# Earlier routing in small groups, slots ordered by ranks of 64, one row copy per token, and scans placed between the gates

## Chip, cores, metric

One core of a Trainium2 chip runs the kernel. The metric is device time in microseconds (us); 2,048 tokens of 128 float32 numbers are processed in one launch.

## Reference

The input x is normalised over its 128 features (xn). Two branches are added to x: a recurrent block and a mixture of 16 experts.

```
def rglru(x, ..., reverse):                      # forward and backward
    x = x @ Wx + bx
    gate_x = sigmoid(x @ Wgx + bgx); gate_a = sigmoid(x @ Wga + bga)
    a = gate_a * sigmoid(a_logit)
    h = linear_scan(a, sqrt(1 - a*a) * (gate_x * x), reverse)
    return h @ Wo + bo
attn = gelu((rglru_fwd(gelu(xn)) + rglru_bwd(gelu(xn))) / 2 + xn) @ ld_W + ld_b + xn
probs = sigmoid(xn @ gate_w.T); top 2 of 16; weights = top / sum
rank  = how many earlier choices fell on the same expert; kept if rank < 320 (capacity)
ffn   = sum over the 2 choices of weight * (gelu(row @ w1[e]) @ w2[e])
out   = x + attn + ffn
```

A scan runs over sequences of 256 tokens. 16 experts of 320 slots make 5,120 slots; a slot that no token takes is a row of zeros.

## The kernel before

One Bass program, its order on every engine written out by hand, engines joined by semaphores. Tokens stand as 16 tiles of 128 rows (index j). Four chunks (index c) of four tiles serve the attention.

**Head.** SP loads x in chunks 0, 2, 3 and ACT chunk 1. DVE takes statistics (`moments`), ACT the root (`root`), DVE the reciprocal (`deviations`); `normalise` (DVE for chunks 0 and 1, ACT for 2 and 3) writes `rows`. PE transposes rows into PSUM, ACT copies them to `xn_t` (`copy_out`), PE makes the gate logits (`logits_chunk`). Products of `ones` with no use (`keep_warm`, L813) stand between these.

**Routing**, in groups of tiles (0,4), (4,12), (12,16). `choose(g)` on DVE finds the best and the second expert of each token with equality, key and maximum operations (L607 to L622) and writes `mask`. `ranks(g)` on PE adds up how many tokens before each one chose each expert, the slot's base added in. `place(g)` on DVE (L630 to L637) makes the slot numbers. POOL then scatters each tile twice, once for each choice, by indirect DMA (L337) into `slot_rows` in DRAM, rows of 129 numbers: the token and its choice number. The second copy of the row is made by POOL (L324) and ACT (L428). `slot_rows` has been filled with empty rows by one large DMA of SP (L234); `choice_rows` with zeros (L241).

**Attention.** PE `projections(c)` and `gates(c, d)` for both directions d, ACT adds biases and takes sigmoids, DVE `decays(c)` forms products, decay and its square, ACT `norms(c)` takes roots after one table load, DVE `scan(c)` multiplies and scans both directions (L685, L690). PE `outputs(c)` (L868, L870) and ACT's gelu (L478) follow. All four scans come after all four gates. Order on DVE: choose and place of groups 0 and 1, choose(2), decays(0), place(2), decays(1), the weights, decays(2), decays(3), scans 0 to 3.

**Experts**, two per pass (a pair), eight pairs, four loop turns of two. SP loads the pair's 640 slots as five tiles of `xe` (L246, L252, L253) once all scatters have landed. PE transposes them, DVE copies to `xe_t` (L703, L724, L726), PE `up` (L901), ACT gelu (L489), PE `down` (L913), DVE copies results to `ye` (L713, L714), and POOL returns five tiles by indirect DMA (L352) into `choice_rows`, by the numbers kept in `tags` (L718). `s_tags_free` lets a pair's tags be overwritten when the pair two before it has been returned.

**Tail.** DVE's sum x + xn (`acc`, L729) is used for the base. After the last return, SP and ACT load `choice_rows` back in pieces, PE and DVE add them with the weights and the result is stored.

## Time and profile before

| | us |
|---|---|
| median of 3 runs | 137.95 (137.82 to 139.93) |
| the profiled execution | 139.54 |
| its span, first to last instruction | 137.7 |
| PE busy | 117.7 |
| DVE busy | 76.1 |
| POOL busy | 75.4 |
| ACT busy | 59.5 |

The span is what the trace covers; the execution's own time is 1.84 us longer. Busy time is that of an engine's instructions with their latency, so PE's share says little about how much of its peak it uses. POOL's busy time is nearly all that of issuing indirect DMAs.

### The profile page before, as it was taken

The numbers are of one execution on the slowest core, as the hardware profiler recorded it, in microseconds if no ns is written. First come the engines' busy times: TensorE is split into PE (matmuls) and PEld (weight loads), VectorE is DVE, ScalarE is ACT, GpSimd is POOL, SyncE is SP. The second block draws the span as 40 slices with busy tenths as digits, with TensorE's granted clock in tenths as the row PEclk, the third lists the DMA queues.
The fourth block names the chain that finished last, engine by engine and source line by source line (L and its number), as shares of the span: only waits on it lengthen the run. The fifth ranks groups of instructions, "written<-read, shape, count | busy, mean of one in ns | idle before, by whom it ended". The sixth has DMA issues, their size and how long they took to land.

```text
span 137.7 us, 1965 instructions
## 1 busy us (share of the span) xinstructions
PE 117.7 (85%) x581; PEld 74.5 (54%) x581; DVE 76.1 (55%) x224; ACT 59.5 (43%) x104; POOL 75.4 (55%) x93
## 2 busy tenths in 40 slices
PE   0949899979989946664999999989969999999981
PEld 0237683533434311111688987969758777654570
DVE  4597766796899599982642633516061505110282
ACT  4037798976576945916123042140404294000031
POOL 6111137777777777830005877777777777780000
PEclk9999999999999999999599999999999999999999
DMA  3899994741211111117323827558464111112994
GB/s 111 245 397 289 321 413 159 163 164 60 62 50 46 58 48 48 58 37 185 103 94 108 255 80 253 193 158 250 139 193 135 48 57 43 36 45 60 343 360 155
DMA packets 17207, 20.73 MB, mean 151 GB/s; under 512 B 2318, under 2 KB 12688, under 8 KB 17200
## 3 DMA queue, kind: packets, MB, share of 16 engines
q1 hardware_dynamic: 9248, 10.41, 24.5%
q10 hardware_dynamic: 5648, 6.03, 14.0%
q0 software_dynamic: 2304, 4.21, 9.2%
q8 instruction: 3, 0.05, 0.2%
q14 instruction: 4, 0.03, 0.1%
HBM read 10.65 MB, written 10.52 MB: 154 GB/s over the span
## 4 chain that ended last, share of the span: by engine, by line
POOL 26%; issue 24%; DMA 17%; PE 17%; DVE 10%; POOLq 2%; ACTq 1%; ACT 0%; DVEq 0%; SPq 0%
POOL slot_rows L337 16%; POOL choice_rows L352 10%; PE ps L901 6%; DMA choice_rows<-ye,tags 6%; PE ps L913 6%; DMA back<-choice_rows 5%; DMA x<-x_d 3%; DMA xe<-slot_rows 2%; DMA slot_rows<-rows,slot 2%; PE ps L777 1%; DVE ye L713 1%; PE ps L787 1%; DVE stats L556 1%; PE ps L891 1%; DVE rows L568 1%
## 5 line engine op out<-in xcount | busy, mean ns | idle before, releaser
L352 POOL DMA_INDIRECT choice_rows<-ye,tags x40 | 39.1, 977 | 25.0 <-DVE ye L714 14.6
L337 POOL DMA_INDIRECT slot_rows<-rows,slot x32 | 31.5, 985 | 12.6 <-issue 12.6
L489 ACT ACTIVATE hid<-ps 128x640 f32<-128x640 f32 x16 | 11.3, 703 | 34.4 <-PE ps L901 34.4
L913 PE MATMUL ps<-w,hid 128*128 128x128 f32 x192 | 22.7, 275 | 0.0
L913 PEld LDWEIGHTS ps<-w,hid 128*128 128x128 f32 x192 | 22.1, 192 | 0.2 <-issue 0.2
L901 PE MATMUL ps<-xe_t,w 128*128 128x320 f32 x64 | 20.4, 465 | 2.0 <-DVE xe_t L703 1.1
L813 PE MATMUL ps<-ones 128*128 128x512 bf16 x50 | 14.5, 438 | 3.2 <-POOL ones L313 3.2
L901 PEld LDWEIGHTS ps<-xe_t,w 128*128 128x128 f32 x64 | 12.5, 206 | 6.9 <-issue 2.4
L806 PE MATMUL ps<-proj,watt 128*128 128x512 f32 x32 | 14.7, 603 | 1.2 <-DVE gate_x L655 1.1
L718 DVE COPY tags<-xe 128x5 int32<-128x5 int32 x8 | 1.5, 193 | 20.4 <-SPq L267 20.4
L806 PEld LDWEIGHTS ps<-proj,watt 128*128 128x128 f32 x32 | 5.5, 189 | 9.6 <-issue 7.0
L813 PEld LDWEIGHTS ps<-ones 128*128 128x128 bf16 x50 | 5.6, 117 | 8.9 <-POOL ones L313 3.2
L868 PE MATMUL ps<-gate_x,watt 128*128 128x512 f32 x8 | 4.5, 644 | 5.8 <-DVE gate_x L690 5.8
L528 ACT COPY acc<-ps 128x256 f32<-128x256 f32 x4 | 1.5, 372 | 18.3 <-PE ps L979 18.3
L690 DVE TENSOR_TENSOR_SCAN gate_x<-decay,ps 128x512 f32<-128x512 f32 x8 | 9.3, 1198 | 0.0
L703 DVE COPY xe_t<-ps 128x640 f32<-128x640 f32 x7 | 5.8, 824 | 6.1 <-PE ps L891 4.8
L713 DVE COPY ye<-ps 128x256 f32<-128x256 f32 x16 | 6.7, 418 | 3.8 <-PE ps L913 3.6
L797 PE MATMUL ps<-xg_t,watt 128*128 128x512 f32 x16 | 7.7, 602 | 0.1
L324 POOL COPY rows<-rows 128x512 f32<-128x512 f32 x3 | 1.8, 616 | 10.0 <-DVE rows L568 6.2
L372 ACT ACT_TABLE_LOAD x5 | 6.4, 1283 | 1.3 <-PEq L1006 1.2
L439 ACT ACTIVATE ps<-ps,cols 128x512 f32<-128x512 f32 x8 | 5.3, 661 | 3.1 <-PE ps L806 3.1
L761 DVE SCALAR_TENSOR_TENSOR acc<-back,weight,acc 128x128 f32<-128x128 f32 x8 | 2.5, 348 | 7.0 <-DMA back<-choice_rows 7.0
(99 smaller groups left out, 167.5 us busy)
## 6 DMA issues: line engine op xcount, KB each, us to landing
w<-w_d ACTq DMA_DIRECT2D x16, 256.0 KB, 3.5
slot_rows<-empty_rows SPq DMA_DIRECT2D x1, 2580.0 KB, 13.8
xe<-slot_rows SPq DMA_DIRECT2D x7, 322.5 KB, 3.7
choice_rows<-zeros SPq DMA_DIRECT2D x1, 2048.0 KB, 15.1
back<-choice_rows SPq DMA_DIRECT2D x4, 256.0 KB, 5.4
back<-choice_rows ACTq DMA_DIRECT2D x4, 256.0 KB, 5.9
x<-x_d SPq DMA_DIRECT2D x3, 256.0 KB, 5.2
choice_rows<-ye,tags POOLq DMA_INDIRECT x40
```

The lines of the kernel that those rows point to most:

```text
L337: pool.indirect_dma_start(slot_rows, bass.IndirectOffsetOnAxis(slot[:, k, j:j + 1], 0), rows[:, j, k, :], None, bounds_check=NSLOT - 1, oo ...
L352: pool.indirect_dma_start(choice_rows, bass.IndirectOffsetOnAxis(tags[:, r, n:n + 1], 0), ye[:, r, n, :], None, bounds_check=last_id, oob_ ...
L372: nc.scalar.activation(unused[:, tables[0]:tables[0] + 1], consts[:, 1:2], func)
L489: nc.scalar.activation(hid[:, o, :, o * HALF:o * HALF + CAP], ps[:, HID[o]:HID[o] + FB, 0:CAP], ACT.Gelu).then_inc(s_gelu, 1)
L690: nc.vector.tensor_tensor_scan(gate_x[:, d, way], decay[:, d, way], ps[:, b + d, there], 0.0, ALU.mult, ALU.add).then_inc(s_h, 1)
L703: nc.vector.tensor_copy(xe_t[:, r, :], xet_ps).then_inc(s_xet, 1)
L713: nc.vector.tensor_copy(ye[:, r, tiles, :], y_ps[:, full, :])
L797: mm(bank(PROJ[d]), watt[:, W_X + d, :], xg_t[:, chunk(c)], start=True, stop=True).then_inc(s_pj_ps, 1)
L806: mm(bank(GATE[2 * d + n]), watt[:, w + d, :], proj[:, d, chunk(c)], start=True, stop=True).then_inc(s_gate_ps, 1)
L813: mm(bank(b), ones[:], ones[:].unsqueeze(1).to_broadcast([P, 4, P]), start=True, stop=True)
L901: last = mm(ps[:, HID[o] + b, 0:CAP], w1[:, r, o, b * P:(b + 1) * P], xe_t[:, r, o * CAP:(o + 1) * CAP], start=True, stop=True)
L913: last = mm(ps[:, RES[o], n * P:(n + 1) * P], hid[:, o, b, n * P:(n + 1) * P], w2[:, r, o, b, :], start=(b == 0), stop=(b == FB - 1))
```

## The change

Groups become (0,2), (2,4), (4,8), (8,16); x comes in five loads. `choose` uses the VectorE instructions max and max_index (eight best values of a lane and their places). `slot_rows` is ordered by part, then expert, then rank in the part: a part is 64 ranks of all 16 experts, and there are five. The empty rows are written in five DMAs, and a scatter of tile j waits only for the parts that its ranks can reach. A row holds 130 numbers: the token, its number and its first expert; the same copy is scattered for both choices, and `keep_tags` finds out by comparing with `expert_of` which choice a slot was. An expert's five parts of 64 now come from five places, so `load_rows` issues four DMAs per pair (half of the partitions each), seven for pair 0. The first pair is worked in steps (`EARLY`): tile 0, tile 1, the rest, with results of tiles 0, 1 and 2 copied and returned one by one. In the tile that both experts share, PE now adds both experts' products into one PSUM place (the other half of the hidden rows is zero), so `results` is one copy per expert. Scan 0 stands between decays(1) and decays(2); ACT takes the roots of chunks 0 and 1 before gates 2 and 3, with table loads to Sqrt, Sigmoid and Sqrt again. The square of chunk 2 goes from DVE to ACT. Memsets of `empty_rows` go from POOL to DVE. The count and place of `keep_warm` products change.

Core of the diff:

```diff
     NC = NT // TC
-    GROUPS = [(0, 4), (4, 12), (12, 16)]
+    GROUPS = [(0, 2), (2, 4), (4, 8), (8, 16)]
+    LOADS = [(0, 2), (2, 4), (4, 8), (8, 12), (12, 16)]
...
+    HALF = 64
+    PARTS = CAP // HALF
...
+    FIRST = P + 1
+    ROW = P + 2
+    WIDE = FIRST + 8
...
+    SHARED = CAP // P
+    EARLY = [(0, 1), (1, SHARED), (SHARED, PT)]
...
+            load_x(0)
             sp.dma_start(wgate[:], w_gate).then_inc(s_wgate, 16)
-            sp.wait_ge(s_empty, 2)
-            sp.dma_start(slot_rows.rearrange("(p a n) r -> p a (n r)", p=P, n=ER),
-                         empty_rows[:].rearrange("p n r -> p (n r)").unsqueeze(1).to_broadcast(
-                             [P, NSLOT // P // ER, ER * ROW])).then_inc(s_slots_empty, 16)
+            load_x(2)
+            sp.wait_ge(s_empty, 1)
+            empty_slots(0)
+            empty_slots(1)
+            load_x(3)
+            empty_slots(2)
+            load_x(4)
+            empty_slots(3)
+            empty_slots(4)
             sp.dma_start(watt[:], w_att.rearrange("d (n f) -> d n f", f=P)).then_inc(s_wts, 16)
             sp.dma_start(cols[:], cols_in).then_inc(s_wts, 16)
-            sp.dma_start(ldb[:], ldb_in.partition_broadcast(P)).then_inc(s_wts, 16)
...
+            def load_parts(q, r, o, first, end, done):
+                tiles = slice((o * PARTS + first) // 2, (o * PARTS + end + 1) // 2)
+                half = (o * PARTS + first) % 2
+                sp.dma_start(xe[half * HALF:(half + 1) * HALF, r, tiles, :],
+                             by_expert[:, bass.ds(q * 2 + o, 1), first:end:2, :].rearrange(
+                                 "p e g r -> p (e g) r")).then_inc(done, 16)
             def load_rows(it, r):
-                q = it * 2 + r
-                sp.dma_start(xe[:, r, :, :], slot_rows[bass.ds(q * (PT * P), PT * P), :].rearrange(
-                    "(n p) r -> p n r", p=P)).then_inc(s_xe[r], 16)
+                for o in range(2):
...
             sp.wait_ge(s_sent, 16 * NT * K)
-            sp.dma_start(xe[:, 0, 0:FT, :], slot_rows[0:FT * P, :].rearrange("(n p) r -> p n r", p=P)).then_inc(s_xe_first, 16)
-            sp.dma_start(xe[:, 0, FT:PT, :], slot_rows[FT * P:PT * P, :].rearrange("(n p) r -> p n r", p=P)).then_inc(s_xe[0], 16)
...
+            pool.wait_ge(s_id, 1)
             for g, (start, end) in enumerate(GROUPS):
                 pool.wait_ge(s_slot, g + 1)
-                pool.wait_ge(s_rows2, end // TC)
                 for j in range(start, end):
+                    for i in range(2 * j, min(2 * j + 2, PARTS)):
+                        pool.wait_ge(s_slots_empty[i], 16)
                     for k in range(K):
                         pool.indirect_dma_start(slot_rows, bass.IndirectOffsetOnAxis(slot[:, k, j:j + 1], 0),
-                                                rows[:, j, k, :], None, bounds_check=NSLOT - 1,
+                                                rows[:, j, 0:ROW], None, bounds_check=NSLOT - 1,
                                                 oob_is_err=False).then_inc(s_sent, 16)
...
+            pool.wait_ge(s_tags, 1)
+            pool.wait_ge(s_y_early, 1)
+            return_tile(0, 0)
+            pool.wait_ge(s_y_early, 2)
+            return_tile(0, 1)
+            pool.wait_ge(s_y, 3)
+            pool.sem_inc(s_turn, 1)
+            return_tile(0, 2)
+            pool.wait_ge(s_y, 4)
+            pool.sem_inc(s_turn, 1)
+            for n in range(3, PT):
+                return_tile(0, n)
...
             load_table(ACT.Sqrt)
             root(0)
             root(1)
             copy_out(0)
+            normalise(1)
+            copy_out(1)
             root(2)
+            normalise(2)
             root(3)
-            normalise(2)
+            copy_out(2)
             normalise(3)
-            copy_out(1)
-            copy_out(2)
-            copy_out(3)
+            root(4)
             load_table(ACT.Gelu_apprx_tanh)
             gelu_in(0)
+            copy_out(3)
             gelu_in(1)
             gelu_in(2)
+            act.wait_ge(s_wts, 32)
+            project(0)
+            copy_out(4)
...
-            nc.scalar.activation(prob[:], best[:], ACT.Sigmoid).then_inc(s_prob, 1)
+            act.wait_ge(s_top, len(GROUPS))
+            nc.scalar.activation(prob[:], top[:, :, 0:K].rearrange("p j k -> p k j"), ACT.Sigmoid).then_inc(s_prob, 1)
+            gates(1)
             project(2)
-            gates(1)
             project(3)
+            load_table(ACT.Sqrt)
+            norms(0)
+            norms(1)
+            load_table(ACT.Sigmoid)
             gates(2)
             gates(3)
-            norms(0)
-            norms(1)
...
+            for n in range(SHARED):
+                act.wait_ge(s_up_early, n + 1)
+                nc.scalar.activation(hid[:, 0, :, n * P:(n + 1) * P], early_up_ps[n], ACT.Gelu).then_inc(s_gelu_early, 1)
+            for o in range(2):
+                lo = SHARED * P if o == 0 else HALF
+                act.wait_ge(s_up_early, SHARED + o + 1)
+                nc.scalar.activation(hid[:, o, :, lo:lo + HALF], early_half_ps[o], ACT.Gelu).then_inc(s_gelu_early, 1)
+            act.wait_ge(s_up, 6)
+            nc.scalar.activation(hid[:, 1, :, P:P + SHARED * P], ps[:, HID[1]:HID[1] + FB, 0:SHARED * P],
+                                 ACT.Gelu).then_inc(s_gelu, 2)
+            refill_first(0)
+            expert(0, 2)
...
+                then_wait(nc.vector.tensor_scalar(logit[:, js, :], logit_ps[g], SAT, None, ALU.min))
+                for j in range(js.start, js.stop):
+                    last = nc.vector.max(top[:, j, :], logit[:, j, :])
+                last.then_inc(s_top, 1)
+                dve.wait_ge(s_top, g + 1)
+                for j in range(js.start, js.stop):
+                    last = nc.vector.max_index(top_id[:, j, :], top[:, j, :], logit[:, j, :])
+                then_wait(last)
+                nc.vector.tensor_tensor(
+                    chosen[:, :, js, :], expert_id[:].unsqueeze(1).unsqueeze(1).to_broadcast([P, K, n, E]),
+                    top_id[:, js, 0:K].rearrange("p j k -> p k j").unsqueeze(3).to_broadcast([P, K, n, E]),
+                    ALU.is_equal).then_inc(s_chosen, 1)
+                dve.wait_ge(s_chosen, g + 1)
                 nc.vector.tensor_tensor(mask[:, js, :], chosen[:, 0, js, :], chosen[:, 1, js, :],
                                         ALU.add).then_inc(s_mask, 1)
...
+                then_wait(nc.vector.tensor_tensor(rank_k[:, :, 0:n, :], chosen[:, :, js, :],
+                                                  rank_ps[g].unsqueeze(1).to_broadcast([P, K, n, E]), ALU.mult))
                 with nc.allow_low_precision("one whole number below 2^24 and zeros are added"):
-                    nc.vector.tensor_reduce(slot[:, :, js], slot_k[:, :, 0:n, :], AX.X, ALU.add).then_inc(s_slot, 1)
-            dve.wait_ge(s_cst, 6)
-            choose(0, prepare_rest)
+                    then_wait(nc.vector.tensor_reduce(rank[:, :, js], rank_k[:, :, 0:n, :], AX.X, ALU.add))
+                nc.vector.tensor_scalar(part[:, :, js], rank[:, :, js], PART_BITS, None,
+                                        ALU.arith_shift_right).then_inc(s_part, 1)
+                nc.vector.scalar_tensor_tensor(place_e[:, :, js], top_id[:, js, 0:K].rearrange("p j k -> p k j"),
+                                               float(HALF), rank[:, :, js], ALU.mult, ALU.add).then_inc(s_part, 1)
+                dve.wait_ge(s_part, 2 * g + 2)
+                nc.vector.scalar_tensor_tensor(slot[:, :, js], part[:, :, js], float(E * HALF - HALF), place_e[:, :, js],
+                                               ALU.mult, ALU.add).then_inc(s_slot, 1)
...
+            statistics(0)
+            variances(0)
+            statistics(1)
+            deviations(0)
+            for j in range(*LOADS[0]):
+                normalise(0, j)
+            variances(1)
+            deviations(1)
+            statistics(2)
+            dve.wait_ge(s_cst, 4)
+            choose(0)
+            variances(2)
             place(0)
+            deviations(2)
+            statistics(3)
+            variances(3)
             choose(1)
+            deviations(3)
+            statistics(4)
             place(1)
+            variances(4)
             choose(2)
+            deviations(4)
+            place(2)
+            for j in range(*LOADS[4]):
+                normalise(4, j)
+            choose(3)
...
+            scan(0)
+            decays(2)
+            decays(3)
+            scan(1)
+            scan(2)
+            scan(3)
...
+                nc.vector.tensor_tensor(second[:, r, :], xe[:, r, :, FIRST].bitcast(i32), expert_of[:],
+                                        ALU.not_equal).then_inc(s_second, 1)
+                dve.wait_ge(s_second, it * 2 + r + 1)
+                nc.vector.tensor_scalar(expert_of[:], expert_of[:], 2, None, ALU.add).then_inc(s_expert, 1)
                 dve.wait_ge(s_tags_free, it * 2 + r + 1)
-                ins = nc.vector.tensor_copy(tags[:, r, :], xe[:, r, :, ID].bitcast(i32))
-                ins.then_inc(s_tags, 1)
+                nc.vector.scalar_tensor_tensor(tags[:, r, :], xe[:, r, :, ID].bitcast(i32), float(K), second[:, r, :],
...
-            dve.wait_ge(s_xet_first_ps, 1)
-            nc.vector.tensor_copy(xe_t[:, 0, 0:FT * P], ps[:, XE_T, 0:FT * P])
-            dve.wait_ge(s_xet_ps, 1)
-            nc.vector.tensor_copy(xe_t[:, 0, FT * P:PT * P], ps[:, XE_T + 1, 0:(PT - FT) * P]).then_inc(s_xet, 1)
+            nc.vector.tensor_tensor(acc[:], x[:], rows[:, :, 0:P], ALU.add).then_inc(s_base, 1)
+            for i, (start, end) in enumerate(EARLY):
+                if end < PT:
+                    dve.wait_ge(s_xet_early_ps, i + 1)
+                else:
+                    dve.wait_ge(s_xet_ps, 1)
+                ins = nc.vector.tensor_copy(xe_t[:, 0, start * P:end * P], bank(EARLY_T[i], (end - start) * P))
+                if end < PT:
...
+            dve.wait_ge(s_down_early, 1)
+            early_results(0, 1, s_y_early)
+            dve.wait_ge(s_down_early, 2)
+            early_results(1, 2, s_y_early)
+            dve.wait_ge(s_down_early, 3)
+            early_results(2, 3, s_y)
+            transposed(0, 1)
+            dve.wait_ge(s_down, 4)
+            early_results(3, PT, s_y)
+            keep_tags(0, 1)
+            results(0, 2)
+            transposed(1, 0)
+            results(0, 3)
+            keep_tags(1, 0)
...
                 n = end - start
-                mm(rank_ps[g], ones[0:1, :], slot_base[:, 0:n, :], start=True, stop=False)
-                mm(rank_ps[g], before[:], mask[:, start:end, :], start=False, stop=False)
+                pe.wait_ge(s_chosen, g + 1)
+                for k in range(K):
...
-            logits_chunk(0)
+            keep_warm(PROJ[0], 2)
+            logits(0)
+            transpose_rows_in(1)
+            keep_warm(PROJ[0], 1)
+            ranks(0)
+            logits(1)
+            keep_warm(PROJ[0], 5)
+            transpose_rows_in(2, 2)
+            ranks(1)
+            keep_warm(PROJ[0], 2)
+            logits(2)
+            transpose_rows_in(3, 1)
             keep_warm(PROJ[0], 4)
-            transpose_chunk(2)
-            transpose_chunk(1)
+            ranks(2)
             keep_warm(PROJ[0], 2)
-            transpose_chunk(3)
-            ranks(0)
-            logits_chunk(1)
-            keep_warm(PROJ[0], 2)
-            logits_chunk(2)
-            keep_warm(PROJ[0], 1)
...
-            pe.wait_ge(s_wts, 48)
+            pe.wait_ge(s_wts, 32)
             projections(0)
+            logits(3)
+            transpose_rows_in(4)
+            logits(4)
             projections(1)
-            ranks(1)
-            pe.wait_ge(s_xnt, NC)
+            pe.wait_ge(s_xnt, len(LOADS))
             gates(0, 0)
             gates(0, 1)
+            ranks(3)
             projections(2)
             gates(1, 0)
             gates(1, 1)
-            ranks(2)
             projections(3)
             gates(2, 0)
             gates(2, 1)
+            pe.wait_ge(s_pj, 2 * NC)
+            pe.wait_ge(s_cst, 5)
+            keep_warm(OUT[0], 4)
+            twice_xn(0)
+            keep_warm(OUT[1], 4)
+            twice_xn(1)
             gates(3, 0)
             gates(3, 1)
...
+            outputs(0)
+            pe.wait_ge(s_h, 4)
             twice_xn(2)
             twice_xn(3)
-            pe.wait_ge(s_gated, 2 * NC - 1)
-            pe.wait_ge(s_gate, 4 * NC - 2)
-            twice_xn(0)
-            twice_xn(1)
-            for c in range(NC):
+            for c in range(1, NC):
...
+            early_transposes(1)
             pe.wait_ge(s_g, NC)
             pe.wait_ge(s_slot, len(GROUPS))
-            with pe.Fori(0, NP // 2 - 1) as it:
+            pe.wait_ge(s_w1[0], 16)
+            for n in range(SHARED):
+                pe.wait_ge(s_xet_early, n + 1)
+                early_up(0, early_up_ps[n], slice(n * P, (n + 1) * P)).then_inc(s_up_early, 1)
+            early_transposes(2)
+            pe.wait_ge(s_w2[0], 16)
...
+            for n in range(SHARED):
+                pe.wait_ge(s_gelu_early, n + 1)
+                early_down(n, 0, n).then_inc(s_down_early, 1)
```

## Rows read from the trace of the kernel before

**Rows 1.** The page's part 4, lines of code by share of the chain
```profile
POOL slot_rows L337 16%; POOL choice_rows L352 10%; PE ps L901 6%; DMA choice_rows<-ye,tags 6%; PE ps L913 6%; DMA back<-choice_rows 5%; DMA x<-x_d 3%; DMA xe<-slot_rows 2%; DMA slot_rows<-rows,slot 2%; PE ps L777 1%; DVE ye L713 1%; PE ps L787 1%; DVE stats L556 1%; PE ps L891 1%; DVE rows L568 1%
```
**Rows 2.** Timeline of POOL: start, us, what, count, idle before it and releaser
```profile
19.01 1.15 POOL L337 DMA_INDIRECT slot_rows<-rows,slot  x1 [3.16 <-issue]
...
59.00 0.98 POOL L337 DMA_INDIRECT slot_rows<-rows,slot  x1 [0.30 <-issue]
73.08 0.97 POOL L352 DMA_INDIRECT choice_rows<-ye,tags  x1 [13.10 <-DVE ye L714]
...
123.10 0.98 POOL L352 DMA_INDIRECT choice_rows<-ye,tags  x1 [0.30 <-issue]
```
**Rows 3.** Timeline of SP's DMA issues
```profile
0.75 1.35 SPq L230 DMA_DIRECT2D x<-x_d  x3
...
61.30 0.39 SPq L252 DMA_DIRECT2D xe<-slot_rows  x1
```
**Rows 4.** Timeline of DVE, scans of the attention to the first result
```profile
47.55 0.69 DVE L685 TENSOR_TENSOR ps<-ps,gate_x 128x512 f32<-128x512 f32 x1 [1.41 <-issue]
...
51.05 0.69 DVE L685 TENSOR_TENSOR ps<-ps,gate_x 128x512 f32<-128x512 f32 x1
...
59.30 2.31 DVE L690 TENSOR_TENSOR_SCAN gate_x<-decay,ps 128x512 f32<-128x512 f32 x2
...
65.55 2.29 DVE L729 TENSOR_TENSOR acc<-x,rows 128x2048 f32<-128x2048 f32 x1
...
72.00 0.27 DVE L714 COPY ye<-ps 64x128 f32<-64x128 f32 x1
```
**Rows 5.** Timeline of PE, last output products and the first pair
```profile
61.66 1.13 PE L870 MATMUL ps<-gate_x,watt 128*128 128x512 f32 x2
...
65.67 4.05 PE L901 MATMUL ps<-xe_t,w 128*128 128x320 f32 x8 [0.94 <-DVE xe_t L726]
...
70.11 2.84 PE L913 MATMUL ps<-w,hid 128*128 128x128 f32 x24
```
**Rows 6.** Timeline of ACT, last gelu of the attention and the table behind it
```profile
62.83 0.69 ACT L478 ACTIVATE xg_t<-ps,bo_half 128x512 f32<-128x512 f32 x1 [2.81 <-PE ps L870]
63.53 1.28 ACT L372 ACT_TABLE_LOAD   x1
64.83 0.20 ACT L372 ACTIVATE unused<-consts 128x1 f32<-128x1 f32 x1
```
**Rows 7.** Timeline of DVE, from the first x to the slots of group 0
```profile
5.08 0.87 DVE L556 BATCH_NORM_STATS2 stats<-x 128x6 f32<-128x128 f32 x4 [2.69 <-DMA x<-x_d]
5.98 0.38 DVE L559 BATCH_NORM_AGGREGATE mv<-stats 128x2 f32<-128x6 f32 x4
...
7.63 1.12 DVE L568 TENSOR_SCALAR rows<-x,mv,rstd 128x128 f32<-128x128 f32 x4
...
12.03 0.23 DVE L607 TENSOR_SCALAR logit<-ps 128x64 f32<-128x64 f32 x1 [0.59 <-PE ps L787]
...
15.95 0.23 DVE L622 TENSOR_TENSOR mask<-chosen 128x64 bf16<-128x64 f32 x1
...
17.62 0.28 DVE L637 TENSOR_REDUCE slot<-slot_k 128x8 int32<-128x128 f32 x1
```
**Rows 8.** The page: GB/s by 40th of the span; an xe load, KB and us
```profile
GB/s 111 245 397 289 321 413 159 163 164 60 62 50 46 58 48 48 58 37 185 103 94 108 255 80 253 193 158 250 139 193 135 48 57 43 36 45 60 343 360 155
...
xe<-slot_rows SPq DMA_DIRECT2D x1, 193.5 KB, 2.6
```
**Rows 9.** Timeline of PE, filling products, logits and the first gates
```profile
3.18 3.59 PE L813 MATMUL ps<-ones 128*128 128x512 bf16 x8 [3.18 <-POOL ones L313]
...
10.05 1.86 PE L787 MATMUL ps<-wgate,xn_t 128*128 128x16 f32 x8 [0.77 <-ACT xn_t L384]
...
24.49 3.68 PE L806 MATMUL ps<-proj,watt 128*128 128x512 f32 x8
```
**Rows 10.** Windows: busy us of each engine, granted TensorE clock, DMA share, GB/s
```profile
66.00:68.00 2.00, 2.00 (x5) 1.21 (x5) 1.84 (x1) 0.00 (x0) 0.00 (x0) 0.50 0.61 159
```

466 lines of the change are left out of this document (256 added, 210 removed).

## The prediction

> **What bounds the kernel now.** I read the chain of work that ended last first, then POOL's timeline, then SP, DVE, PE and ACT around the place where POOL has to wait. The chain belongs to two lines of indirect DMAs on POOL [rows 1]. POOL's timeline shows why. The 32 scatters into slot_rows (L337) run from 19.01 to the last at 59.00, one every 1.28 us; the 40 returns into choice_rows (L352) start at 73.08 and the last at 123.10, which is 39 steps of 1.283 with no stall among them [rows 2]. So the end is the first return, plus 50.0 us, plus a tail of 14.6. Between 60 and 73 us POOL does nothing: two other chains decide when it goes on.
>
> One is the scatter: 2.3 us after its last start SP loads xe, at 61.30 [rows 2, 3]. The other is the attention. DVE's last two scans run from 59.30 to 61.61 (call that end E), PE's last product starts at 61.66, ACT's last gelu at 62.83, then a table load at 63.53; the first up product starts at 65.67, the second half of the first result is copied at 72.00 to 72.27, and the first return starts at 73.08 = E + 11.5 [rows 2, 4 to 6]. The two chains end within a microsecond of each other, so a change that advances one alone buys nothing. Three things have to be priced: the scatter, E, and the stretch from E to the first return.
>
> **Head and scatter.** Before, x is there at 5.08, the slots of group 0 at 17.90, and the first scatter starts 1.11 later [rows 2, 7]. The first load is now half as large. Its time is bounded by 2.6 us (193.5 KB on quiet queues) and 4.33 (256 KB, issued at 0.75 with three more behind it) [rows 3, 7, 8]; I take 3.1, so it is there at 3.85. Two tiles instead of four: statistics 0.75, root and reciprocal 0.6, two normalised tiles (0.28 each) and a hand-over 0.65, to 5.85 [rows 7]. Transposes end 0.5 later; two filling products at 0.45 (8 took 3.59) and four logit products at 0.23 (8 took 1.86) follow, to 8.2 [rows 9].
>
> The choice replaces thirteen dependent VectorE operations (12.03 to 16.18) by a cut, a max and a max_index per tile, one comparison and one mask [rows 7]. No row shows max or max_index. I bound the two together, per tile, by 0.15 (two steps of the bn_aggr row, 0.075 each) and by 0.50 (two of the operations of that old chain, about 0.25 from start to start); they read 16 numbers a lane and do not depend on their neighbours, so they are nearer the small row: 0.30. The Trainium skill (VectorE: DVE Perf Modes, section "Two Vector instructions with no wait between them") counts the search for an index as two instructions, a load of values and a find. By an estimate from it a tile would have three steps of about 0.1, which is 0.30 too; no run so far shows it.
>
> So choose(0) is 1.45, to 9.65; ranks 0.6; place(0) 1.0, slots at 11.25, first scatter at 12.35: 6.7 us earlier. Slots are emptied in five parts on SP's queue, and loads 3 and 4 stand behind parts 2 and 3 of them. From the bytes moved by slice [rows 8], with 0.5 for landing, parts 0 and 1 are done by 8.3, x of tiles 8 to 11 by 8.9, the rest of x by 10.9, the last part by 14.6 and the attention's weights by 16.5. They are asked for at 12.35, 11.3, 14.5, 17.5 and 19.95, so I cost the new order at nothing; with that cover gone, a late load 4 would delay all below one for one. The memsets moved to DVE (0.6) end before x is there. The copies of rows are dropped from POOL and ACT, 0.6 on ACT's side. ldb and the zeroing of choice_rows go later, but nothing asks for them before 69.
>
> Later groups: from 11.25, statistics, variances and deviations 1.6, choose(1) 1.35, statistics of the last load 1.2, place(1) 1.0, to 16.4 (POOL, 1.1 after that, is wanted at 17.5: no stall); variances 0.4 and choose(2) 2.1, to 18.9; ranks on PE to 19.5. Then PE's queue holds, ahead of the attention's gates: filling 0.45, projections(0) 1.9, logits(3) and the last transposes 1.0, the wait for ACT's copy_out(4) 0.65, logits(4) 0.55, projections(1) 1.9 (a 512-wide pass is 0.46). gates(0,0) start at t0 = 25.95, against 24.49 before [rows 9]. That 1.5 is the price of the early head. Place(3) stands behind choose(3) (3.5) and decays(0): slots at 33.1, POOL at 34.2 where 32.9 is wanted, a stall of 1.3. Sixteen scatters on, SP loads xe at 56.0 instead of 61.30.
>
> **Attention.** From t0: gates(0) 3.7, ranks(3) 0.9, projections(2) 1.9, gates(1) 3.7, ACT's last of them 0.8: t0 + 11.0. project(2), PE's projections(3) and project(3) 3.4. A table of 1.28 with its hand-over 1.5 and the first root 0.6: scan(0) can start at t0 + 16.5, while DVE has been idle since about t0 + 12.8. It takes 3.50 (47.55 to 51.05) [rows 4, 9]. ACT needs 1.7 for the other roots and 1.5 for the Sigmoid table, so gates(2) begin at t0 + 19.7. There gates(2) and gates(3) run in a ring: ACT 0.69, DVE 0.61, PE 0.92 [rows 4, 6, 9]; I place the end of decays(3) at t0 + 26.1. Three scans of 3.50 end at t0 + 36.6; before it was 61.61 - 24.49 = 37.1. So the split takes one scan and one square off the end and pays with two table loads and waits of DVE: worth 0.5. E = 25.95 + 36.6 = 62.55, 0.9 later than before. xe lands near 58.7, 5 us before PE asks: the scatter has left the path.
>
> In the rows a table load is 1.28 and a useful activation starts at once behind it and its dummy [rows 6]. The Trainium skill (ScalarE: Activation LUTs, section "What ACT_TABLE_LOAD costs") adds about 1.38 us of drain to each switch. The trace shows no such gap between the load and the next activation; by the page the two further switches would cost an estimated 2.4 us more and the result would be about 137.
>
> **From E to the first return**, 11.5 before. New: DVE does acc (2.29, now ahead of the copies) and two copies of 128 columns 0.55, while ACT's gelu and table end at E + 3.35. The up product of tile 0 is done by then (four passes of 0.11, as the 24 down passes in 2.84); gelu of 256 columns 0.4; down 0.6. DVE is held by the copy of three tiles and three tag operations until E + 5.2; result 0.25; POOL 0.8 later (72.27 to 73.08): E + 6.3 [rows 2, 4, 5]. Before, the granted clock was 0.50 (1.2 GHz) in 66 to 68 us, after PE had waited between its output products [rows 10]. Now twice_xn fills some of those waits and the new products are short and apart: nothing if the clock stays up, 1.0 if not. I take 0.5. First return: 62.55 + 6.8 = 69.35, 3.7 earlier.
>
> What is late next: PE does a pair in about 5.4, POOL's five returns take 6.4, so later pairs stay hidden; pair 0's tile 3 and pair 1 reach POOL within 0.4 of its demand: 0.4 lost. xe comes in four DMAs of 0.39 issue instead of one, 1.2 later [rows 3], with 5 us of spare; tag operations add 0.3 under the same cover. With the cover gone, each of eight pairs would cost 1.5.
>
> **Sum.** Span 137.7 - 3.7 + 0.4 = 134.4. The profiled execution took 139.54, 1.84 more than its span, so 136.2 on its own scale. The median of the runs shown, 137.95, is 1.6 below it: 134.6, which is 2.4% less.
>
> **Rivals.**
> (a) The forecast, 133.2 to 136.2: chance 0.45.
> (b) Head at its low bounds (0.15 a tile, x in 2.6 us), ring without waits, clock held up: t0 at 24.25, E at 60.3. 134.6 - 2.25 - 0.5 = 131.8. For: my hand-overs are counted one by one and may overlap. Against: DVE, PE and ACT each wait in turn. Chance 0.20.
> (c) The change does not do what it says: the attention eats the gain. About twelve hand-overs between t0 and E at 0.2 more each put E at 65: 134.6 + 2.4 = 137.0, no change. For: POOL idles until E, so 6.7 us of earlier scatter is worth nothing alone, and DVE idles 3.7 us before scan(0). Against: the products and activations are those of before. Chance 0.27. (The page's drain would end here too.)
> (d) Slower: max and max_index are long. On DVE's way to t0 and decays(0) stand 16 of them; each 0.1 a tile costs 1.6 us. At 0.50 the time is 137.8; from 0.68 it passes 140.7. For: no row of either. Against: 0.50 is already the dependent row. Chance 0.08.
>
> **How the numbers follow.** (a) gives 134.6. The range runs from (b) to the time at (d)'s upper bound: 131.8 to 138.0. A measurement tells about 2% from no change, so faster means below 135.2: (b) and some 0.32 of (a)'s 0.45, 0.52. Slower is (d), 0.08. The rest is 0.40.
>
> **What would show it.** First scatter near 12.4, steps of 1.28, a stall of about 1 us ahead of scatter 17; first gate product near 26; scan(0) near 42.5 with DVE idle before it; last scan's end near 62.5; DVE's acc ahead of the copies; first return near 69.4 and no gap over 1 us behind it. I am wrong if the last scan ends outside 60.5 to 64.5, or if the returns stall at each pair.

## The result and the profile after

| | before | after | predicted |
|---|---|---|---|
| median of 20 runs each | 138.95 us (137.82 to 141.81) | 137.53 us | 134.6 |
| ratio of undisturbed runs | | 0.9724, 95% interval 0.968 to 0.9768 | 0.976 |
| profiled execution, span | 139.54, 137.7 | 135.0, 133.2 | span 134.4 |

Faster: by 2.8% between undisturbed runs, by 1.0% between the medians. The ratio counts only the six quickest of the changed kernel's 20 executions (134.0 to 135.8 us, the profiled one among them; the others reach to 141.0, and one took 418) and most of those of before, so that it tells what the change gives in its quick executions and the median what it gives in the usual one.

The page of the changed kernel: span, part 1 and the chain by engine and line.

```profile
span 133.2 us, 2103 instructions
PE 118.0 (89%) x614; PEld 76.6 (57%) x614; DVE 73.2 (55%) x260; ACT 64.3 (48%) x117; POOL 72.6 (55%) x85
PE 49%; DMA 13%; DVE 12%; issue 9%; ACT 7%; POOL 5%; POOLq 1%; ACTq 1%; DVEq 0%
PE ps L1064 13%; PE ps L1049 8%; PE ps L946 8%; PE ps L937 6%; POOL choice_rows L396 5%; DMA back<-choice_rows 5%; DVE gate_x L792 4%; PE ps L956 3%; DMA w<-w_d 3%; PE ps L927 3%; DMA x<-x_d 2%; PE ps L1039 2%; PE ps L1084 2%; ACT L445 2%; PE ps L917 2%
```

The scatter, 16% of the chain in [rows 1], is gone from it. POOL's timeline of the changed kernel, the rows that answer to [rows 2] (the idle time, in brackets, is that just before the instruction):

```profile
11.57 1.13 POOL L387 DMA_INDIRECT slot_rows<-rows,slot  x1 [8.52 <-DVE slot L718]
...
32.87 1.05 POOL L387 DMA_INDIRECT slot_rows<-rows,slot  x1 [0.56 <-issue]
...
52.44 0.97 POOL L387 DMA_INDIRECT slot_rows<-rows,slot  x1 [0.30 <-issue]
66.56 0.97 POOL L396 DMA_INDIRECT choice_rows<-ye,tags  x1 [13.15 <-DVE ye L851]
...
74.80 0.97 POOL L396 DMA_INDIRECT choice_rows<-ye,tags  x1 [1.73 <-DVE ye L819]
...
118.19 0.97 POOL L396 DMA_INDIRECT choice_rows<-ye,tags  x1 [0.30 <-issue]
```

The last scatter starts 6.56 us earlier, the first return 6.52, the last return 4.91: 1.87 is lost in waits behind the first return, most of it (1.43) at the first return of pair 1 (74.80), and 0.27 is won by a step of 1.276 instead of 1.283. The tail is 15.0 instead of 14.6. So 137.7 - 6.52 - 0.27 + 1.87 + 0.42 = 133.2.

The attention, first on PE (answers to [rows 9]), then on DVE and on ACT (to [rows 4, 6]), timelines of the changed kernel:

```profile
24.64 3.60 PE L946 MATMUL ps<-proj,watt 128*128 128x512 f32 x8
```
```profile
8.21 0.25 DVE L689 MAX8 top<-logit 128x8 f32<-128x16 f32 x2
8.50 0.09 DVE L693 MATCH_VALUE_LOAD rows<-top,logit 128x8 f32 x1
8.58 0.17 DVE L693 FIND_INDEX8 rows<-top,logit 128x8 uint32<-128x16 f32 x1
...
40.53 0.69 DVE L788 TENSOR_TENSOR ps<-ps,gate_x 128x512 f32<-128x512 f32 x1 [3.54 <-issue]
...
58.20 2.32 DVE L792 TENSOR_TENSOR_SCAN gate_x<-decay,ps 128x512 f32<-128x512 f32 x2
60.43 2.27 DVE L834 TENSOR_TENSOR acc<-x,rows 128x2048 f32<-128x2048 f32 x1
```
```profile
38.41 1.28 ACT L445 ACT_TABLE_LOAD   x1
39.70 0.20 ACT L445 ACTIVATE unused<-consts 128x1 f32<-128x1 f32 x1
...
62.43 1.28 ACT L445 ACT_TABLE_LOAD   x1
63.73 0.20 ACT L445 ACTIVATE unused<-consts 128x1 f32<-128x1 f32 x1
63.84 0.75 ACT L580 ACTIVATE hid<-ps 128x256 f32<-128x256 f32 x2
```

The first gates are at t0 = 24.64, as before (24.49). The last scan ends at E = 60.52, 35.9 behind t0; before it was 37.1. From E to the first return it is 6.04 us, where it was 11.5. That last stretch is where most of the time came from.

### The profile page after: what moved, and what is told of

The parts are those of the page before. It is cut to its first block, busy times and chain, and to the rows that moved or that the text cites. A ratio compares the mean times of both kernels' runs of the same rounds, so it can differ in the third digit from the quotient of the medians.

```text
span 133.2 us, 2103 instructions
## 1 busy us (share of the span) xinstructions
PE 118.0 (89%) x614; PEld 76.6 (57%) x614; DVE 73.2 (55%) x260; ACT 64.3 (48%) x117; POOL 72.6 (55%) x85
## 4 chain that ended last, share of the span: by engine, by line
PE 49%; DMA 13%; DVE 12%; issue 9%; ACT 7%; POOL 5%; POOLq 1%; ACTq 1%; DVEq 0%
PE ps L1064 13%; PE ps L1049 8%; PE ps L946 8%; PE ps L937 6%; POOL choice_rows L396 5%; DMA back<-choice_rows 5%; DVE gate_x L792 4%; PE ps L956 3%; DMA w<-w_d 3%; PE ps L927 3%; DMA x<-x_d 2%; PE ps L1039 2%; PE ps L1084 2%; ACT L445 2%; PE ps L917 2%
## 5 line engine op out<-in xcount | busy, mean ns | idle before, releaser
L565 ACT ACTIVATE hid<-ps 128x640 f32<-128x640 f32 x14 | 9.8, 703 | 28.5 <-PE ps L1049 28.5
L956 PE MATMUL ps<-ones 128*128 128x512 bf16 x72 | 19.8, 411 | 2.4 <-POOL expert_id L370 2.4
L1064 PEld LDWEIGHTS ps<-w,hid 128*128 128x128 f32 x168 | 19.8, 192 | 2.8 <-ACT hid L565 1.5
L1049 PE MATMUL ps<-xe_t,w 128*128 128x320 f32 x56 | 16.4, 437 | 0.0
L956 PEld LDWEIGHTS ps<-ones 128*128 128x128 bf16 x72 | 7.4, 107 | 10.0 <-issue 2.5
L1049 PEld LDWEIGHTS ps<-xe_t,w 128*128 128x128 f32 x56 | 10.1, 190 | 3.6 <-DVE xe_t L809 0.2
L819 DVE COPY ye<-ps 128x256 f32<-128x256 f32 (+1 forms) x14 | 6.8, 491 | 9.8 <-PE ps L1064 9.4
L950 PE MATMUL ps<-xn_t,twice 128*128 128x512 f32 x8 | 4.0, 605 | 3.1 <-DVE gate_x L792 3.1
L758 DVE TENSOR_TENSOR gate_x<-ps,proj 128x512 f32<-128x512 f32 x8 | 5.5, 689 | 2.0 <-ACT ps L512 2.0
L891 DVE TENSOR_TENSOR acc<-acc,ps 128x256 f32<-128x256 f32 x4 | 1.7, 422 | 8.5 <-PE ps L1159 8.5
```

Of the source, the lines that this page charges most:

```text
L565: nc.scalar.activation(hid[:, o, :, o * HALF:o * HALF + CAP], ps[:, HID[o]:HID[o] + FB, 0:CAP], ACT.Gelu).then_inc(s_gelu, 1)
L819: nc.vector.tensor_copy(ye[:, r, tiles, :], bank(RES[o], n * P).rearrange("p (n d) -> p n d", d=P)).then_inc(s_y, 1)
L956: mm(bank(b), ones[:], ones[:].unsqueeze(1).to_broadcast([P, 4, P]), start=True, stop=True)
L1049: last = mm(ps[:, HID[o] + b, 0:CAP], w1[:, r, o, b * P:(b + 1) * P], xe_t[:, r, o * CAP:(o + 1) * CAP], start=True, stop=True)
L1064: last = mm(result_ps(tile), hid[:, o, b, n * P:(n + 1) * P], w2[:, r, o, b, :], start=(b == 0 and (o == 0 or n > 0)), stop=(b == FB - 1 a ...
```

## The experiments

All are edits of the changed kernel (line numbers of each differ a little). First the changed kernel again, unedited.

**again.** 

> The changed kernel once more, beside the others, as their common reference. First scatter 11.6, gates start 24.6, last scan ends 60.5, first return 66.6, span 133 to 134 us if the granted clock stays at 1.00 after the last scan; if it falls there, as it did in the kernel before (0.50 in 66 to 68 us), up to 2 us more.

Median 138.09 (134.73 to 138.45, 4 runs), profiled span 136.0. Windows and timeline of PE in that execution:

```profile
8.00:9.50 1.50, 1.03 (x7) 0.48 (x7) 1.36 (x13) 0.44 (x2) 0.00 (x0) 0.89 0.90 307
9.50:11.00 1.50, 1.50 (x6) 0.95 (x7) 1.36 (x10) 0.51 (x2) 0.00 (x0) 0.50 1.04 390
11.00:13.00 2.00, 2.00 (x7) 0.91 (x6) 1.86 (x15) 1.62 (x5) 1.24 (x2) 0.50 1.07 390
```
```profile
27.06 3.60 PE L946 MATMUL ps<-proj,watt 128*128 128x512 f32 x8
```

The granted clock is 0.50 (1.2 GHz) from 9.5 to about 16 us, the first gates come 2.4 us later than in the other profile of the same kernel, and the span is 2.8 longer. The attention itself takes 35.9 us here too. The other 0.4 stands behind E: the first return is at E + 6.43, as the clock fell once more, and the four twice-x products at 55.99 take 2.87 us for 1.98. Two profiles show this; the other executions have only their times.

**no_split.** 

> Scan 0 back behind the last decays and all roots behind the last sigmoid, with two table loads fewer; nothing else is changed. Theory of the prediction (the split is worth one scan and one square less two table loads and the waits for them, about 0.5 us): last scan ends near 60.7 instead of 60.5, span within 0.7 us of the changed kernel. Rival (the split is what the attention gained): last scan ends 3 us or more later, near 64, and the span grows by 3 us.

```diff
-            load_table(ACT.Sqrt)
-            norms(0)
-            norms(1)
-            load_table(ACT.Sigmoid)
             gates(2)
             gates(3)
             load_table(ACT.Sqrt)
+            norms(0)
+            norms(1)
             square(2)
...
-            scan(0)
             decays(2)
             decays(3)
+            scan(0)
```

Median 139.9 (10 runs), ratio to before 1.005 (0.9998 to 1.0103). First gates at 25.37, last scan's end at 65.64: the attention takes 40.3 instead of 35.9, and the whole gain is gone. The theory failed; the rival came, and larger. PE shows why, timeline of this run:

```profile
41.67 1.03 PE L954 MATMUL ps<-ones 128*128 128x512 bf16 x4
42.53 1.02 PE L948 MATMUL ps<-xn_t,twice 128*128 128x512 f32 x2
43.39 1.03 PE L954 MATMUL ps<-ones 128*128 128x512 bf16 x4
44.26 1.02 PE L948 MATMUL ps<-xn_t,twice 128*128 128x512 f32 x2
45.11 3.60 PE L944 MATMUL ps<-proj,watt 128*128 128x512 f32 x8
```

3.4 us of filling and twice-x products stand ahead of gates(3). Under scan(0) they are hidden; without it gates(3) waits for them. That they, and ScalarE's squares, make up the 4.4 us is tested by the next run. If so, 4.4 us is not the price of the split, but of half of a change.

**old_order.** 

> The changed kernel with the whole of the old order of the attention: scan(0) and its square roots behind gates(3), gates(3) on TensorE straight behind gates(2) with the filling and the twice-x products after it, and the squares of chunk 2 back on VectorE. The run without the split took 40.3 us from the first gates to the end of the scans, against 35.9 with it and 37.1 in the kernel before. My theory: what cost that run its 4.4 us was TensorE's 3.3 us of filling and twice-x products that stood ahead of gates(3), and the 2.1 us of squares on ScalarE, both cheap only under scan(0); with them out of the way the attention takes 37.1 again, so that the split by itself is worth 1.2 us: last scan end near 62.5 for first gates at 25.4, span 134.5 at the same clock, 1.2 over the changed kernel. Rival: the new order of ScalarE's and TensorE's work behind the gates is slow by itself, and it stays at 39 to 40, span 137.

```diff
             gates(2, 0)
             gates(2, 1)
+            gates(3, 0)
+            gates(3, 1)
             pe.wait_ge(s_pj, 2 * NC)
...
             twice_xn(1)
-            gates(3, 0)
-            gates(3, 1)
```
with the edit of no_split, and the squares of chunk 2 on DVE again. Median 137.73 (136.05 to 139.69, 4 runs), profiled span 134.3. First gates at 25.30, last scan's end at 62.12: 36.8, against the 37.1 that was expected and 35.9 with the split. The theory held: the split by itself is worth 0.9 us, and the other 3.5 were the order that goes with it and the place of the squares, which this run moves together. The first return is at E + 6.05, as in the changed kernel.

**unstaged**, the first pair as every other pair of the old loop, with only its transposes in two parts. 

> The first pair goes through the same loop as the others: five transposes, two copies, up products of 320 columns, results copied per expert, the sum x + xn behind the copies as before. Theory (the stretch from the last scan to the first return was cut from 11.5 to 6.0 us by staging, and 1.7 us of it is lost again as POOL waits at pair 1): first return near 72.0, no waits behind it, span 3.5 to 4 us above the changed kernel. Rival (POOL's later waits give most of it back, since TensorE's chain through pairs 0 and 1 is the same): span less than 1.5 us above.

```diff
-            for g in range(2 * SHARED):
-                load_parts(0, 0, 0, g, g + 1, s_xe_early[g // 2])
...
+            for o in range(2):
+                for first in range(2):
+                    load_parts(0, 0, o, first, PARTS - first, s_xe_early[o])
...
-            with pool.Fori(1, NP // 2) as it:
+            with pool.Fori(0, NP // 2) as it:
```

Median 135.46 (134.01 to 138.53, 5 runs), ratio 0.9635 (0.9545 to 0.9725). POOL's timeline of this run:

```profile
68.85 0.97 POOL L394 DMA_INDIRECT choice_rows<-ye,tags  x1 [14.82 <-DVE ye L790]
70.13 0.97 POOL L394 DMA_INDIRECT choice_rows<-ye,tags  x1 [0.30 <-issue]
...
118.62 0.97 POOL L394 DMA_INDIRECT choice_rows<-ye,tags  x1 [0.30 <-issue]
```

E is 61.15. The first return is at E + 7.7, 1.7 later than staged, but none of the 39 behind it waits, and the last is at E + 57.5; staged it is at E + 57.7. The theory, 3.5 to 4 us, failed; the rival came. Staging brings the first return forward and PE's work on pair 1 does not follow, timelines of PE and DVE in the changed kernel, staged:

```profile
72.31 1.60 PE L1064 MATMUL ps<-w,hid 128*128 128x128 f32 x12 [0.30 <-DMA w<-w_d]
```
```profile
65.47 0.49 DVE L851 COPY ye<-ps 128x128 f32<-128x128 f32 x2
...
73.58 0.42 DVE L819 COPY ye<-ps 128x256 f32<-128x256 f32 x1 [3.21 <-PE ps L1064]
```

From the first result of pair 0 to the first of pair 1 DVE's copies are about 8.3 us apart, unstaged 5.5 (67.61 to 73.12). POOL waits there for what staging had won. It gains nothing.

**no_fill**, the changed kernel without any of the filling products in the head. 

> All filling products ahead of the first projections are left out; nothing else is changed. If they keep TensorE at its higher level in the head: transposes, logits and at first the projections take about twice as long each, slots of group 0 about 0.3 us later at most (two filling products stood ahead of the logits), gates start 2 to 3 us later, span plus 2 to 2.5 us. Rival (TensorE waits for VectorE and ScalarE there, so its level does not matter): gates start within 0.5 us of 24.6, span the same or 0.5 us less.

Median 140.04 (137.75 to 140.56, 10 runs), ratio 0.9946 (0.9888 to 1.0004). PE's timeline of this run, and a window of it:

```profile
25.41 1.89 PE L927 MATMUL ps<-wgate,xn_t 128*128 128x16 f32 x8 [0.68 <-ACT xn_t L458]
27.14 3.50 PE L937 MATMUL ps<-xg_t,watt 128*128 128x512 f32 x4
30.48 1.02 PE L946 MATMUL ps<-proj,watt 128*128 128x512 f32 x2
```
```profile
24.00:30.00 6.00, 5.33 (x16) 3.37 (x15) 2.56 (x26) 3.39 (x5) 4.48 (x6) 1.00 0.17 56
```

The projections take 3.50 where the changed kernel has 1.96, so PE ran at its lower level until about 30 us. First gates at 30.48, 5.8 later; the first return is 5.85 later and the span 5.0 longer, twice what was expected. That is the price in this execution: it is one of six between 140.0 and 140.6 us, and the other four, of which there is no profile, lie between 137.7 and 139.0. By the two ratios to before, 0.9946 and 0.9724, filling is worth about 3 us, an estimate. And the granted clock reads 1.00 all through: in this stretch the durations tell, not that column.

**late8**, the scatter held back until the first projection is done. 

> The changed kernel, but GpSimd starts its scatter only when the first projection product is done (about 18.7 instead of 11.6 us), everything else alone. Gathers of the first pair then start near 61.5 instead of 54.7, and land near 64.5 to 65 where TensorE asks for them at 61.5. If the early scatter is what brought the time from the last scan to the first return down from 11.5 to 6.0 us, the first return comes 3 to 4 us later (about 70) and the span is 2 to 3.5 us up, as part is taken back from the waits at the second pair of experts. Rival: the scatter had 4 us of slack anyway and the products of TensorE set the start of the experts; then the span stays within 1 us.

```diff
             pool.wait_ge(s_id, 1)
+            pool.wait_ge(s_pj_ps, 1)
```

Median 141.09 (140.24 to 141.9, 4 runs), ratio 1.0213 (1.0133 to 1.0293), profiled span 138.7. Scatter from 20.15, its last at 60.15. Timelines of PE and POOL and a window of this run:

```profile
65.23 0.33 PE L1076 MATMUL ps<-ident,xe 128*128 128x128 f32 x1 [3.50 <-DMA xe<-slot_rows]
66.53 0.48 PE L1076 MATMUL ps<-ident,xe 128*128 128x128 f32 x1 [0.97 <-DMA xe<-slot_rows]
66.80 1.99 PE L1085 MATMUL ps<-xe_t,w 128*128 128x128 f32 x8
```
```profile
71.77 0.97 POOL L397 DMA_INDIRECT choice_rows<-ye,tags  x1 [10.65 <-DVE ye L852]
```
```profile
66.00:70.00 4.00, 3.45 (x15) 3.16 (x16) 0.55 (x2) 0.77 (x2) 0.00 (x0) 0.50 0.48 102
```

The return is 5.2 us late where 3 to 4 were expected, and the span is 5.5 up where 2 to 3.5 were. PE waits for gathered rows, and after that wait its clock is at the lower level: the up products of the first tiles take 1.99 instead of 1.13. A wait ahead of PE is paid twice.

**late3**, held back less, until the third load's transposed rows are copied. 

> The changed kernel with the start of GpSimd's scatter held back until the third load's transposed rows are copied (14.0 us in the changed kernel), so that it starts near 15.3 and its last DMA near 55.5, 3.1 us later than in the changed kernel. With a scatter that ended 7.7 us later the first return was 5.2 us late. If the scatter has some 3.5 us of spare ahead of TensorE's first transposes of the gathered rows, this run keeps the time of the changed kernel: first return 6.0 us after the last scan, span 133 to 134 at the full clock. Rival: the early gathers also take bandwidth and queue time from nothing else, and every us of lateness shows; then first return and span are 1.5 to 3 us up.

```diff
             pool.wait_ge(s_id, 1)
+            pool.wait_ge(s_xnt, 3)
```

Median 136.66 (135.78 to 138.24, 4 runs), ratio 0.9866 (0.9811 to 0.9921), span 135.0. This execution had the lower clock in the head (first gates at 27.35, E = 63.22). The last scatter starts at 56.42 and the first return at 69.28, E + 6.06, as in the changed kernel. The expected span did not come, for the head's reason; the expected stretch from E did. As E was late too, this only shows that a lead of 6.8 us of the last scatter over E is enough, where the changed kernel has 8.1 and the kernel before had 2.6.

**acc_late.** 

> The changed kernel with the 2.27 us sum of x and its normalised rows moved on VectorE from ahead of the first copies of the gathered rows to behind the tags of the second pair of a group, where VectorE is idle for 3.2 us, and the down weights of the second pair loaded with the first ones in the head. ScalarE loads its table until 63.8 and can start the first activation no earlier, so the first return should move by no more than 0.1 us (66.5); the 0.30 us that TensorE waits for those weights at 72.3 goes, and so 0.3 us of the span. Rival: the sum holds the copies up and with them all that follows, then first return and span come 0.6 to 0.9 us earlier.

```diff
-            nc.vector.tensor_tensor(acc[:], x[:], rows[:, :, 0:P], ALU.add).then_inc(s_base, 1)
...
             keep_tags(0, 1)
+            nc.vector.tensor_tensor(acc[:], x[:], rows[:, :, 0:P], ALU.add).then_inc(s_base, 1)
...
             load_w2(0, 0)
+            load_w2(0, 1)
...
-            refill_first(0)
+            load_w1(1, 0)
```

The last two parts load pair 1's down weights in the head. Median 135.85 (135.02 to 139.17, 4 runs), profiled span 133.8. The first return did not come earlier (66.97). No wait shows at pair 1, but a longer return stands in its place, timelines of POOL and DVE in this run:

```profile
70.00 0.97 POOL L396 DMA_INDIRECT choice_rows<-ye,tags  x1 [0.78 <-DVE ye L851]
71.56 2.72 POOL L396 DMA_INDIRECT choice_rows<-ye,tags  x1 [0.60 <-issue]
74.59 0.97 POOL L396 DMA_INDIRECT choice_rows<-ye,tags  x1 [0.30 <-issue]
```
```profile
71.15 2.29 DVE L864 TENSOR_TENSOR acc<-x,rows 128x2048 f32<-128x2048 f32 x1
73.68 0.42 DVE L820 COPY ye<-ps 128x256 f32<-128x256 f32 x1 [0.24 <-PE ps L1065]
```

One return takes 2.72 instead of 0.97, while DVE forms its sum beside it. It came again, 2.72, in the second run with the late sum. Where the sum stood before, POOL was idle. Pair 1's first result is copied 6.71 behind the first return, where it was 7.02: the 0.3 of the weights. Without the long return POOL would still have waited at pair 1, by an estimate 0.8: the copy ends at 74.10, POOL started 0.8 behind it in the changed kernel, and it would have been free for that return at 74.1.

**more_fill.** 

> The changed kernel with five more filling products on TensorE in the head: three ahead of the first ranks (idle 0.8 us there), one each behind the first logits' wait and the second logits. In the changed kernel's slower executions the clock is at its lower level from 9.4 to 16 us and the first gates come 2.4 us later. If that fall follows on TensorE's idle stretches at 5.5 to 9.2, these products hold the clock in more of the executions: the median falls from 137.5 to near 135, the fastest stay at 134. Rival: the fall has another cause, or the extra products only delay the ranks: the same spread, median 137 to 138.

```diff
             pe.wait_ge(s_wgate, 16)
-            keep_warm(PROJ[0], 2)
+            keep_warm(PROJ[0], 3)
             logits(0)
             transpose_rows_in(1)
-            keep_warm(PROJ[0], 1)
+            keep_warm(PROJ[0], 4)
             ranks(0)
             logits(1)
-            keep_warm(PROJ[0], 5)
+            keep_warm(PROJ[0], 6)
```

Median 135.46, and all four runs within 135.02 to 135.68, ratio 0.9786 (0.973 to 0.9843): the theory held. The first gates are at 24.42. What is left is a second place, windows and timeline of PE in this run:

```profile
53.50:57.00 3.50, 3.50 (x6) 1.47 (x7) 3.50 (x7) 3.44 (x5) 0.00 (x0) 0.63 0.14 37
```
```profile
53.35 2.77 PE L950 MATMUL ps<-xn_t,twice 128*128 128x512 f32 x4 [3.08 <-DVE gate_x L792]
```

Behind an idle stretch of 3.08 us the clock falls, the twice-x products take 2.77 instead of 1.98, and the first return is at E + 6.4 (E is 60.3). The changed kernel's timeline has the same idle stretch, and no fall behind it:

```profile
53.57 1.98 PE L950 MATMUL ps<-xn_t,twice 128*128 128x512 f32 x4 [3.08 <-DVE gate_x L792]
```

**fill_gap.** 

> The run with more filling in the head, and twelve filling products more in TensorE's idle stretch of 3.1 us between the first chunk's output products and the end of scan 1 (into a bank of the gates that is free by then; the square roots of chunk 3 wait for them). In the run with more filling the clock was at its lower level from about 53.5 to 57 us, behind that idle stretch, its output products were late by it, and the first return came 6.5 us after the last scan instead of 6.0. If the idle stretch is what lets the clock fall there, these products keep it up: first return 66.2, the span 133.0 to 133.3 in nearly every execution, median near 134.7. Rival: the fall comes at that point whatever TensorE does; then nothing changes from 135.4.

```diff
             outputs(0)
+            pe.wait_ge(s_gate, 4 * NC)
+            pe.wait_ge(s_gated, 2 * NC)
+            keep_warm(NORM[3], 11)
+            mm(bank(NORM[3]), ones[:], ones[:].unsqueeze(1).to_broadcast([P, 4, P]), start=True,
+               stop=True).then_inc(s_filled, 1)
             pe.wait_ge(s_h, 4)
```

This stands on top of more_fill; ACT's roots of chunk 3 wait for `s_filled`.

Median 135.28 (134.81 to 136.23, 6 runs), ratio 0.9758 (0.9704 to 0.9811). The same window reads 1.00 now:

```profile
53.50:57.00 3.50, 3.01 (x10) 1.25 (x8) 3.50 (x7) 3.45 (x5) 0.97 (x1) 1.00 0.12 37
```

and the first return is back at E + 6.05. One profile would not show this, as the changed kernel's had no fall either. All of them together do better: of the eight in which PE is idle for 3.1 to 3.3 us ahead of these twice-x products, four show the fall (again, unstaged, acc_late, more_fill) and four do not (the changed kernel, no_fill, late3, late8); of the three with that stretch filled, none does. That speaks for the filling and is no proof. The median is not the expected 134.7, and not measurably better than that of more_fill. In the profiled execution the clock fell at about 22 us, and the first gates came at 25.93; why the other five are not quicker is not shown.

**fill_gap_acc_late.** 

> The same and the late sum of x and the rows, with the early down weights. In that run the 1.7 us wait at the first return of the second pair was gone, but one return that took 2.7 us hid what it gave. If pair 1 is held by the weights and the sum, the span falls by another 0.3 to 0.8, to about 132.4; if TensorE's products hold it, it stays at 133.0.

Median 137.22 (135.0 to 138.14, 6 runs). Not the gain of 0.3 to 0.8: the long return is there, and three of six runs take 137.9 to 138.1. In the profiled one of these six filling products at 11.55 take 2.72 us, twice their time, so the lower level held until about 14 us, and the first gates are at 27.55. Filling takes longer too when the clock stays low. With no fall in the gap the late sum can be judged by itself: from t0 to the first return it is 41.85 here and 41.93 in fill_gap, so the sum did not hold the first return up.

**fill_gap_unstaged.** 

> More filling, the filled gap, and the first pair as in the old loop, not staged. Without the staging the first return came 7.7 us after the last scan and no return behind it waited, and the end was 57.5 us behind the last scan, against 57.7 with it. Theory: staging gives nothing that GpSimd's returns don't lose again at the second pair, so this is as fast as the first of these three, median 134.3 to 135. Rival: at the higher clock the staged pair is ahead by the 1.3 us that it brings the first return forward.

Median 135.75 (134.31 to 136.16, 6 runs), ratio 0.9761 (0.9704 to 0.9818), to 0.9758 with the staging. The times show no gain of staging, as the theory says, though the median is above the expected 134.3 to 135. The first return is at E + 7.23, 1.2 behind that of fill_gap, and the last at E + 57.0, 0.6 ahead of it: with no fall in the gap either way, staging is worth nothing.

No version is measurably faster at its best than the changed kernel (134.04; unstaged 134.01). With more filling the executions lie closer: all 16 of more_fill, fill_gap and fill_gap_unstaged within 134.3 to 136.3, where 8 of the 23 of the changed kernel are below 136.3.

## Why the prediction was right, and where it was not

The sign and the main mechanism were right: the two chains of [rows 1, 2] both had to be moved (late8 and no_split undo one each, and no gain is left), the scatter left the path, and the first return begins the last stretch. It does not set the end by itself, as unstaged shows. 134.6 was forecast, inside (a)'s 133.2 to 136.2. The undisturbed ratio of 0.9724 is 135.1 on before's median; the median itself, 137.53, is outside (a) and near (c)'s 137.0, though (c)'s mechanism did not come. The terms of the profiled execution, one by one:

| step | predicted | measured |
|---|---|---|
| x there | 3.85 | 4.09 |
| max and index, a tile | 0.30 | 0.24 |
| slots of group 0 | 11.25 | 10.57 |
| first scatter | 12.35 | 11.57 |
| wait ahead of scatter 17 | 1.3 | 0.26 |
| xe asked for | 56.0 | 54.7 |
| first gates, t0 | 25.95 | 24.64 |
| scan(0) starts | t0 + 16.5 | t0 + 15.9 |
| last scan ends, E | t0 + 36.6 | t0 + 35.9 |
| first return | E + 6.8 | E + 6.04 |
| lost behind it | 0.4 | 1.87 |
| tail | 14.6 | 15.0 |

**The head** was oversized by 1.3 at t0, and not where it looks. The slots of group 0 came 0.7 early, with ranks at 0.3 for 0.6 and x 0.24 late; PE was free of the third group's ranks at 17.58 for 19.5, 1.9 early in all, of which the choices are about 0.3. The step that lays out PE's queue from there to the gates was too short: 7.06 for 6.45, as logits(3), the last transposes and logits(4) take 0.8 more than their terms. Filling at 0.45 and logits at 0.23 a product are durations of [rows 9] at the lower clock; in the changed kernel two filling products at 6.35 take 1.06, five at 9.90 take 1.24, and eight logits at 14.16 take 1.04. The step missed that this is not one number: t0 is 24.64 at one level, 27.06 when the clock falls at 9.5 us, 30.48 without filling. That the clock in the head can decide 2.4 us, from one execution to the next, stood in no term and no rival. It goes far to explain that the median fell by 1.4 us and not by the 4.5 of the profiled spans, and more_fill bears it out, but not every execution has a profile. Scaling by before's profiled execution, which stood 1.6 above the median, has the same flaw: it does not carry over to a kernel whose executions spread otherwise.

**The choice.** MAX8 takes 0.71 for eight tiles and each pair of load and find 0.15 from start to start, 0.24 a tile together. Rival (d) was wrong at its condition (at its 0.50 a tile the sum gives 137.8; the range was closed at 138.0). The Trainium skill (VectorE: DVE Perf Modes, "Two Vector instructions with no wait between them") has the index search as two instructions, and the trace agrees: MATCH_VALUE_LOAD, then FIND_INDEX8.

**The attention.** "The split takes one scan and one square off the end and pays with two table loads and waits of DVE: worth 0.5": 0.9 by old_order, which moves the order and the squares back with it. The start of scan(0), gates(2) at t0 + 18.95 for 19.7, and E are all early by 0.6 to 0.7, as a block: the hand-overs up to scan(0) were priced a little high, and nothing behind it. Rival (c), 0.2 more at each hand-over, did not come, in again as well. The idle time of DVE before scan(0), 3.54, is the 3.7 that the working gives. The table loads leave no gap: 38.41 to the first root at 39.81 is 1.40, load and dummy. By the drain of the Trainium skill (ScalarE: Activation LUTs, "What ACT_TABLE_LOAD costs") the two further switches would have cost an estimated 2 times 1.38, which is 2.8 and not the 2.4 of the prediction, for a result of about 137.4; no drain is seen behind any load of these rows, and the measurement decides.

**E to the first return.** Every piece came as laid out (ACT is free of its table at 63.84 for 63.87, DVE of copies and tags at 65.4 for 65.7), except the 0.5 set aside for the clock, which stayed up. The working lays the stretch out by the staged first pair and gives its parts no share of the 5.5 us. The runs do: staging has 1.2 to 1.7, and gives it back; 3.8 are in unstaged too, which has 7.7. The rows divide these 3.8, an argument that no run takes apart. Before, PE's first transposes start at E + 2.39, behind a wait for the rows, and in unstaged at E + 1.50: 0.9. The eight up products take 4.05 before, where the granted clock is 0.50 [rows 5, 10], and 2.42 in unstaged (at 64.19): 1.6. The other 1.2 lie in the order of the loop, with the down products of the first expert ahead of the next transposes and one copy less ahead of the first return.

**What is late next.** "Pair 0's tile 3 and pair 1 reach POOL within 0.4 of its demand: 0.4 lost" is the step that failed: 1.87. It took PE's 5.4 us a pair as the pace from the first return on, but PE begins the staged pair in short products and pair 1 behind them: the first results of the two pairs are 8.3 us apart, not 5.5, and PE waits 0.3 of it for the down weights. POOL's sixth return waits 1.43 longer than the step. The errors are 2.03 too late at E and 0.76 too long up to the first return, against 1.5 too little lost behind it and 0.4 in the tail; they come out within 1.2 us of the span. The total is near partly because these cancel, which is luck.

**The scatter.** "5 us of spare" was near, though the working has two small slips: 34.2 and 15 more steps and 2.3 make 55.7, not 56.0, and pair 0 has seven loads where it had two, not four for one. In late8 its last start is 7.7 us later and PE waits 3.50 for the first gathered rows, so 4.2 were spare (late3 shows 1.3 of them to be without effect). Before, the last scatter led E by 2.6 us, now by 8.1; by these numbers, an estimate, about 1.3 of the 5.5 us were needed, the rest is cover.

Rival (b), 131.8, had the head at its low bounds and no loss behind. Its t0 of 24.25 and E of 60.3 came within 0.4, by luck in part, as its conditions did not: x took 3.34 and not 2.6, and a tile 0.24 and not 0.15. What kept the span from it is the wait at pair 1 and the tail.

What stays open: what lets the clock fall in the head in one execution and not in the next (five filling products more kept all 16 executions of three runs below 136.3, and did not in three of six with the late sum). The 0.4 of the tail need not belong to the change: in the profiles of the runs it lies between 14.4 and 15.1.
